# Second layer of a four-layer graph kernel: slot order, tile shapes and the engine of its normalisations

**Profile.** The page is one execution under the profiler, slowest core; times in us unless marked ns, Lnnn a source line. Parts: engine busy times, 40 slices in busy tenths (PEclk is TensorE's granted clock), DMA queues, the critical chain, the costliest instruction groups (busy, mean ns, idle before and its releaser), DMA issues. The chain is left out here.

```text
span 2849.0 us, 59573 instructions
## 1 busy us (share of the span) xinstructions
PE 2723.7 (96%) x23360; PEld 2353.9 (83%) x23360; DVE 2089.8 (73%) x4962; ACT 1142.9 (40%) x2241; POOL 1380.4 (48%) x1255
## 2 busy tenths in 40 slices
PE   8999999999949999999999977999999999999997
PEld 7899888888948888888888866888888888888886
DVE  5788888888855765775775766777887777777776
ACT  2344344434422232232232223444445445555554
POOL 6755755665556655555555553322322223333333
PEclk9999999999979999999999998999999999999998
DMA  5011211211131110110110103011111101212111
GB/s 152 30 51 54 66 63 39 65 52 51 46 117 36 53 31 27 49 31 27 49 36 22 49 12 92 29 46 49 50 49 50 49 26 59 64 49 62 61 50 58
DMA packets 135015, 146.06 MB, mean 51 GB/s; under 512 B 57296, under 2 KB 132688, under 8 KB 134736
## 3 DMA queue, kind: packets, MB, share of 16 engines
q1 hardware_dynamic: 134736, 142.25, 16.4%
HBM read 91.89 MB, written 50.33 MB: 50 GB/s over the span
## 5 line engine op out<-in xcount | busy, mean ns | idle before, releaser
L1135 DVE TENSOR_TENSOR l_val<-l_ring,l_vec 64x384 f32<-64x384 f32 x512 | 284.5, 556 | 75.2 <-PE l_ring L950 68.1
L950 PE MATMUL l_ring<-whi,l_hhi 128*128 128x384 f32 x1152 | 272.7, 345 | 5.8 <-POOL wlo L79 5.8
L950 PE MATMUL l_ring<-wlo,l_hhi 128*128 128x384 f32 x1152 | 263.6, 337 | 0.0
L950 PE MATMUL l_ring<-whi,l_hlo 128*128 128x384 f32 x1152 | 263.5, 336 | 0.0
L1467 PE MATMUL h_ring<-h_hhi,whi 128*128 128x512 f32 x576 | 240.6, 418 | 13.5 <-DVE h_zb L1782 6.6
L680 POOL TENSOR_TENSOR l_hlo<-l_hf,l_hhi 128x512 fp32r<-128x512 f32 x96 | 128.6, 1362 | 255.5 <-DVE l_hhi L477 255.5
L1873 POOL TENSOR_TENSOR h_proba<-h_proba,h_mx 128x512 f32<-128x512 f32 x96 | 100.6, 1048 | 290.3 <-DVE h_mx L1732 290.3
L445 ACT ACTIVATE l_mt<-l_ring 128x512 f32<-128x512 f32 x192 | 115.1, 600 | 291.8 <-PE l_ring L345 291.8
L1467 PE MATMUL h_ring<-h_hlo,whi 128*128 128x512 f32 x576 | 227.9, 396 | 0.0
L1467 PE MATMUL h_ring<-h_hhi,wlo 128*128 128x512 f32 x576 | 227.4, 395 | 0.0
L1873 POOL TENSOR_TENSOR h_probb<-h_probb,h_mx 128x512 f32<-128x512 f32 x96 | 100.2, 1044 | 259.3 <-DVE h_mx L1732 259.3
(11 more groups left out here) (221 smaller groups left out, 6671.4 us busy)
## 6 DMA issues: line engine op xcount, KB each, us to landing
l_hf<-xt SPq DMA_DIRECT2D x16, 864.0 KB, 5.4
l_x<-x SPq DMA_DIRECT2D x16, 768.0 KB, 4.5
h_xa<-x SPq DMA_DIRECT2D x32, 384.0 KB, 5.1
h_xb<-x SPq DMA_DIRECT2D x32, 384.0 KB, 5.2
x<-l_zfa SPq DMA_DIRECT2D x8, 768.0 KB, 3.5
x<-l_zfb SPq DMA_DIRECT2D x8, 768.0 KB, 4.3
l_xa<-x SPq DMA_DIRECT2D x16, 384.0 KB, 3.2
l_xb<-x SPq DMA_DIRECT2D x16, 384.0 KB, 3.1
```

Source lines behind the costliest of these rows:

```text
L950: mm = nc.tensor.matmul(ring[k % RING][:, 0:D], hh[:, c, first:first + P], ww[:, c, :], start=(j == 0), stop=(j == len(terms) - 1))
L1135: ins = nc.vector.tensor_tensor(val[half, (g + b) % GRAPHS, 0:D], ring[k % RING][half, 0:D], bias[half, :], ALU.add)
```

**Timings so far.**

| what | before |
|---|---|
| median of 3 runs | 2851.74 us (2850.05 to 2851.88) |
| profiled execution | 2850.9 us, span 2849.0 us |
| PE busy | 2723.7 us (96%) |
| DVE busy | 2089.8 us (73%) |
| ACT busy | 1142.9 us (40%) |
| POOL busy | 1380.4 us (48%) |
| mean granted clock | 0.984 |
| stretch 1000 to 1700 us (second layer) | PE busy 688.84, DVE 470.34, ACT 199.03, POOL 388.54 of 700 |
| stretch 100 to 700 us (first layer) | PE busy 595.07, DVE 496.62 of 600 |

**Computes.**

```python
x = _layernorm(x + _L0_gnn_ref(x, adj, ...))   # softmax scores h h^T, masked; three projections; two inner passes
x = _layernorm(x + _L1_gnn_ref(x, adj, ...))   # below
x = _layernorm(x + _L2_gnn_ref(x, adj, ...))   # 12 heads, adj as an additive bias, output projection
x = _layernorm(x + _L3_gnn_ref(x, adj, ...))   # 12 heads, adj as a mask

def _L1_gnn_ref(h, adj, W_left, W_right, W_lin, b_lin, ln_a, ln_b):
    adj_tri = jnp.triu(adj, k=1)
    diag_mask = jnp.triu(adj, k=0) - adj_tri
    for l in range(2):
        m_left = jnp.einsum('bsh,oh->bso', h, W_left[l])
        m_right = jnp.einsum('bsh,oh->bso', h, W_right[l])
        u_left = jnp.einsum('bih,bjh->bij', h, m_left) / temper
        u_right = jnp.einsum('bih,bjh->bij', h, m_right) / temper
        u = u_left * adj_tri + u_left * diag_mask + u_right * jnp.swapaxes(adj_tri, 1, 2)
        delta_exp_u = jnp.exp(u) * adj
        attention = delta_exp_u / (jnp.sum(delta_exp_u, axis=2, keepdims=True) + 1e-10)
        h_lin = jnp.einsum('bsh,oh->bso', h, W_lin[l]) + b_lin[l]
        h = jax.nn.relu(_layer_norm(jnp.matmul(attention, h_lin), ln_a[l], ln_b[l]))
    return h
```

**Change tried.** In the second layer the transposes for slot n+1 move ahead of the scores, with two buffers for the turned input and its high and low parts and three for the rows of x. The scores become 32-row outputs of 96 columns, both sides side by side, so that half of each unneeded triangle is left out. The context, so far one 128 by 128 block-diagonal product per tile, becomes one 64 by 64 product per graph, in four banks; the graphs change places between the inner passes, so the adjacency is loaded for each slot. Scale and shift of both normalisations go from VectorE to ScalarE. In the first layer the context takes four banks instead of two. In the last two layers the logits get a buffer of their own, and two VectorE operations on them become one.

```diff
+    XBUFS = 3
+    def from_x(n):
+        return n % 4 < 2
+
+    def group(n):
+        return 2 * (n // 4) + n % 2
+
+    def finished(n):
+
+        if n % 4 == 3:
+            return [(n - 1, 2 * (n // 4))]
+        return [(n - 2, 2 * (n // 4) - 1)] if n >= 4 and n % 4 == 1 else []
+
+    def context_order(n):
+
+        return (0, 1, 2, 3) if n % 4 < 2 else (0, 2, 1, 3)
...
-        hf = sb("hf", [P, KC, RW])
-        hhi = sb("hhi", [P, KC, RW], F32R)
-        hlo = sb("hlo", [P, KC, RW], F32R)
-
-        e = sb("e", [P, T, 2, S] if soft else [P, T, S])
-        dt_ = sb("dt", [P, GRAPHS, S])
+        hf = [sb(f"hf{a}", [P, KC, R]) for a in "ab"]
+        hhi = [sb(f"hhi{a}", [P, KC, R], F32R) for a in "ab"]
+        hlo = [sb(f"hlo{a}", [P, KC, R], F32R) for a in "ab"]
...
+        scores = ctx.enter_context(nc.psum_tensor("l1_scores", [P, 512], F32))
+        cbank = [ctx.enter_context(nc.psum_tensor(f"l1_ctx{k}", [P, 512], F32)) for k in range(3)]
+        context_banks = (*cbank, ring[3])
+
+        def value_bank(n, k):
+            return cbank[2] if k == 3 and from_x(n) else cbank[k % 2]
...
+            def load_adj(n):
+                g, l, a = 2 * (n // 4) + n % 2, n % 4 // 2, n % 2
                 for b in range(2):
+                    for tile, src in ((adjt[a], adjt_d), (adjn[a], adj_d)):
+                        sync.dma_start(tile[S * b:S * b + S, :, :], src[l][b][g]).then_inc(adj_loaded[a], 16)
...
+                if n + 2 < 4 * iters:
+                    sync.wait_ge(mask_done, n + 1)
+                    sync.wait_ge(d_done, n + 1)
+                    load_adj(n + 2)
...
+                        pe.wait_ge(ml_evac, 2 * KC * (n - 1) + (5, 6, 3)[c])
                     for t in range(T):
                         mm = nc.tensor.transpose(ring[c][:, t * P:(t + 1) * P], src[:, t, c * P:(c + 1) * P], sh.ident[:, :])
                     mm.then_inc(t_done, 1)
...
-            def context(n):
-                pe.wait_ge(d_done, n + 1)
-                pe.wait_ge(v_evac, NROW * (n + 1))
-                for t in range(T):
-
-                    pe.wait_ge(c_evac, T * n + max(t - 1, 0))
-                    for b in range(2 if soft else 1):
-                        out = slice(S * b, S * b + S) if soft else slice(0, P)
-                        cols = dt_[:, 2 * t + b, :] if soft else dt_[:, 2 * t:2 * t + 2, :].rearrange("p b i -> p (b i)")
-                        mm = nc.tensor.matmul(cbank[t % 2][out, 0:DV], cols, val[:, 2 * t + b if soft else t, :],
-                                              start=True, stop=True)
-                    mm.then_inc(c_done, 1)
...
-                values(n, w0 + 2, range(0, 2), lambda k: cbank[k % 2], free)
+            def pair_scores(n):
+                pe.wait_ge(cleared, 1)
                 pe.wait_ge(ml_evac, 2 * KC * (n + 1))
-                pe.wait_ge(d_done, n)
-                for w in range(2):
-                    for t in range(T):
-                        for c in range(KC):
-                            for b in range(2):
-                                graph = slice((2 * t + b) * S, (2 * t + b + 1) * S)
-                                mm = nc.tensor.matmul(scores[0][S * b:S * b + S, (w * T + t) * S:(w * T + t + 1) * S],
-                                                      mt[:, w, c, graph], hf[:, c, graph],
-                                                      start=(c == 0), stop=(c == KC - 1))
+                pe.wait_ge(mx_done, n)
+                for t in range(T):
+                    for c in range(KC):
+                        for b in range(2):
+                            for half in range(2):
+                                g, first = 2 * t + b, S * b + Q * half
+                                mm = nc.tensor.matmul(
+                                    scores[first:first + Q, t * P + Q * half:t * P + Q * half + 3 * Q],
+                                    hf[n % 2][:, c, g * S + Q * half:g * S + Q * half + Q],
+                                    sides[:, c, g, :, :, :].rearrange("p h w i -> p (h w i)")[:, Q * half:Q * half + 3 * Q],
+                                    start=(c == 0), stop=(c == KC - 1))
                 mm.then_inc(u_done, 1)
-                values(n, w0 + 2, range(2, 4), lambda k: cbank[k % 2], free)
-                if not (last and s == 3):
-                    transposes(n + 1, 1 - a, s in (0, 3), i + (s == 3))
+
+            def context(n):
+                pe.wait_ge(d_done, n + 1)
+                for p in range(2):
+                    pe.wait_ge(v_evac, NROW * n + 3 + p)
+                    for y in range(2):
+                        for b in range(2):
+                            t, out = (2 * y + p, 2 * p + b) if n % 4 < 2 else (2 * p + y, 2 * b + p)
+                            rows = slice(S * b, S * b + S)
+                            mm = nc.tensor.matmul(context_banks[out][S * y:S * y + S, 0:DV], dt_[rows, t, :],
+                                                  val[rows, t, :], start=True, stop=True)
+                    mm.then_inc(c_done, 1)
+
+            pe.wait_ge(sh.const_in, sh.const_count)
+            transposes(0)
+            for n in range(4 * iters):
+                i, s, last = n // 4, n % 4, n + 1 == 4 * iters
+                w0 = first_weight + 3 * (s // 2)
+                if s % 2 == 0:
+                    pe.wait_ge(sh.w_ready, w0 + 3)
+                projections(n, w0)
+                values(n, SLOT[w0 + 2], range(0, 2))
+                if not last:
+                    transposes(n + 1)
+                pair_scores(n)
+                values(n, SLOT[w0 + 2], range(2, 4))
                 context(n)
...
+            def projections_out(n, ks):
+                for k in ks:
+                    act.wait_ge(ml_done, 2 * KC * n + k + 1)
                     act.wait_ge(u_done, n)
...
+                    nc.scalar.activation(sides[:, k % KC, :, :, 1 - k // KC, :],
+                                         ring[k % RING][:, :].rearrange("p (g h i) -> p g h i", h=2, i=Q), ACT.Copy)\
+                        .then_inc(ml_evac, 1)
+
+            def context_out(n):
+                for k, t in enumerate(context_order(n)):
+                    act.wait_ge(c_done, 2 * n + k // 2 + 1)
+                    act.wait_ge(z0_done, T * n)
+                    nc.scalar.activation(craw[:, t, :], context_banks[t][:, 0:DV], ACT.Copy).then_inc(c_evac, 1)
+
+            def apply(n):
+                a = n % 2
                 act.wait_ge(ab_done, n + 1)
...
                 for t in range(T):
                     nc.scalar.activation(z[a][:, t, :], craw[:, t, 0:D], ACT.Identity, scale=AA[:, t:t + 1],
                                          bias=BB[:, t:t + 1]).then_inc(z0_done, 1)
 
...
+            chunks(0)
+            for n in range(4 * iters):
+                projections_out(n, range(0, 2))
+                if n:
+                    apply(n - 1)
+                projections_out(n, range(2, 2 * KC))
+                if n + 1 < 4 * iters:
+                    chunks(n + 1)
+                for m, g in finished(n):
+                    final_apply(g)
+                act.wait_ge(mx_done, n + 1)
+                nc.scalar.activation(e[:, :, :].rearrange("p t (h i) -> p t h i", h=2), ut[:, :, :, 0, :], ACT.Exp, scale=scale).then_inc(e_done, 1)
+                context_out(n)
+            apply(4 * iters - 1)
+            final_apply(groups - 1)
 
...
+            def one_side(n):
+                i, a = n // 4, n % 2
...
+                dve.wait_ge(mask_done, n + 1)
+                steps.after(nc.vector.tensor_tensor(ut[:, :, :, :, :].rearrange("p t h w i -> p (t h w i)"), scores[:, :],
+                                                    mask[a][:, :, :, :, :].rearrange("p t h w i -> p (t h w i)"), ALU.mult))
+                nc.vector.tensor_tensor(ut[:, :, :, 0, :], ut[:, :, :, 0, :], ut[:, :, :, 1, :], ALU.add).then_inc(mx_done, 1)
+
+            def deltas(n):
+                a = n % 2
+                dve.wait_ge(e_done, n + 1)
+                dve.wait_ge(c_done, 2 * n)
+                nc.vector.tensor_tensor(dt_[:, :, :], e[:, :, :], adjt[a][:, :, :], ALU.mult).then_inc(d_done, 1)
+
+            def normalise(n):
...
+            for n in range(4 * iters):
+                i, s, l = n // 4, n % 4, n % 4 // 2
+                if s == 2:
+                    dve.wait_ge(vec_in[1], 16 * nvec)
+                split_weights(sh, dve, "hi", *weights_of_slot(i, s))
+                for m, g in finished(n):
+                    final_sum(m, g, g % 2)
+                    final_stats(g)
+                values_out(n, l, range(0, 2))
+                for m, g in finished(n):
+                    final_shift(g)
+                if n + 1 < 4 * iters:
+                    high_parts(n + 1)
+                one_side(n)
+                values_out(n, l, [2])
+                deltas(n)
+                values_out(n, l, [3])
+                normalise(n)
...
```

(212 more changed lines are left out.)

386 lines of the change are left out of this document (78 added, 308 removed).

**Predicted.** The prediction took TensorE to bound the kernel. Context 35, scores 10, first layer 4 and logits 1 summed to 50 us off 2852, giving 2802 us, with a range of 2775 to 2835 us.

**Outcome.** Faster: a run takes 2.5% less time than it did.

The changed kernel took 2779.51 us (2777.82 to 2782.03, 4 runs) against 2850.89 us (2848.35 to 2851.88, 4 runs), a ratio of 0.9752 with a 95% interval of 0.9741 to 0.9764: 71.4 us less. The profiled spans are 2849.0 and 2776.0 us.

| stretch | before, us | after, us | difference |
|---|---|---|---|
| start to the second layer's first transposes (the first layer and the handover behind it) | 842.16 | 833.34 | -8.8 |
| first transposes to the last context of the second layer | 850.66 | 789.54 | -61.1 |
| handover to the last two layers | 27.27 | 28.65 | +1.4 |
| last two layers | 1128.91 | 1124.47 | -4.4 |

The account below looks back on a forecast made before the run.

Parts of the forecast that it names:

- TensorE bounds the second layer: Second layer: TensorE is busy 688.84 of 700 us, so a microsecond off a slot's matrix work is worth 32 in total.
- The context: Second layer's context: 16 instructions of 64 by 64, three or four abreast, save 0.9 to 1.3 us a slot, some 35 us.
- The scores: Second layer's scores: still 96 instructions, now of 96 columns, four abreast; 0.3 us less a slot, 10 us in all.
- The earlier transposes: Second layer: transposes start about 15.7 us into the slot, after GpSimd's rows at 14.1; fits with about 1 us left.
- ScalarE's scale and shift: Normalisations: ScalarE replaces 3.06 us of VectorE on the way to GpSimd's longer work, so the earlier transposes just fit.
- The final sums: Second layer, slower case: final sums delay the values by over 1.7 us in a slot, ending at 2865 us; slower, chance 0.05.
- The first layer: First layer's wider context banks: give back at most part of 0.4 us a slot, say 4 us.
- The last two layers: Logits of the last layers, off the path: 1 us.

**Why the prediction was right, and where terms were mis-sized.**

The main cause of the 71 us is the tile shapes of the second layer's scores and context. They leave out array work that the result does not need (the zero half of the context's block-diagonal products, a quarter of the scores' outputs) and still keep four tiles abreast on the matrix array. With both shapes undone and all the rest of the change kept, the kernel took 2839.9 us instead of 2779.51, so the shapes carry 60 us. The forecast was 2802 us, 50 us off, with a range of 2775 to 2835; the measured time lies near the fast end of it.

- **TensorE bounds the second layer, and a microsecond off a slot counts 32 times.** Right: the slot went from 26.29 to 24.06 us, and the layer from 850.66 to 789.54 us. That is 61 us and not 32 times 2.23 us, because 12.3 us of new waits stand against it.
- **The context: 16 products of 64 by 64, three or four abreast, 0.9 to 1.3 us less a slot.** Right: from its start to the next projection it took 1.53 us instead of 2.60. Sixteen instructions at the 0.325 us of one alone would be 5.2 us, so 3.4 ran abreast. Dropping the zero blocks pays only if all four quarters of the array are used: with the graphs kept in place, so that two quarters are used, the same 16 products took 2.74 us and the kernel 2819.56 us. The Trainium skill, "TensorEngine Tiling (Array Packing)", Tiling Modes, lists four tiles for 64 by 64; the trace agrees, with 1.9 abreast on two of them and 3.4 on four. The Trainium skill, "TensorEngine Tiling (Array Packing)", Gotcha 1: PSUM Pressure, says that different row tiles cannot access one PSUM bank at the same time. The kernel with the graphs kept in place had both row halves write different partition halves of one bank, and still ran 1.9 abreast; there the measurement decides.
- **The scores: 0.3 us a slot, as no small tile showed much under 0.031 us an instruction.** The direction was right, and this term was the most mis-sized: 2.11 us instead of 2.95, 0.83 us a slot or 27 us in all before waits, where 10 were counted. I read 0.031 us as a floor of the instruction. It was the time of 64 columns two abreast (an estimated 0.027 us by the 0.325 us for 385 columns). Ninety-six columns alone would be an estimated 0.081 us and took 0.022, 3.7 abreast. The Trainium skill, "TensorEngine Tiling (Array Packing)", Tiling Modes, lists four tiles for 128 by 32, and the trace agrees with 3.7. The new shape computes three quarters of the outputs, and 0.75 x 2.95 us is already 2.21. The shape by itself is worth 19 us: with 64 by 64 scores put back alone the kernel took 2798.79 us. The other 7 us go into the wait for VectorE, which was 5.1 us there.
- **The earlier transposes just fit, with about 1 us left.** Right: the rows were ready 14.25 us into the slot and the transposes could start at 15.66 us. But I took the new order as a mere risk. It is a condition of the gain: with the old order put back alone the kernel took 2805.51 us, since PE then waits 25.3 us for high parts and 7.4 us for low parts that the 2.60 us of the old context had covered. By itself the order brings next to nothing: with the large shapes the new order and ScalarE's normalisations together left the layer at 848.61 us against 850.66.
- **ScalarE's scale and shift takes 3.06 us off the way to GpSimd's work, so that the rows are ready in time.** That reason did not hold: with both normalisations back on VectorE the rows were ready 14.31 us into the slot instead of 14.25, and the transposes waited no more than before. The move pays elsewhere, in VectorE's work ahead of the context: the wait there was 22.6 us instead of 12.3, and the kernel took 2793.17 us. The sum had no term for it. Some 3 us of the profiled difference are two stretches at a lower granted clock.
- **The final sums could delay the values by over 1.7 us in a slot.** They cost 0.79 us in one slot of four, about 6 us. The other half of the 12.3 us was not foreseen: 3.34 and 2.98 us in the second and third slots, behind a conversion of high parts that took 6.14 and 5.78 us beside GpSimd's work on weights, and 2.19 us without it. The sum had no term for these waits, and none for the 0.2 us that projections and the 0.16 us that transposes gave back in a slot; the two about cancel, by luck.
- **The first layer: 4 us, part of 0.4 us a slot.** The row that this rests on shows 0.4 us as the total of one wait, beside 5.9 us of idle time in all, and not as a figure per slot. Still the size was near: from context to next product it took 2.69 us instead of 3.05. Counting a part of it was too low: the second layer starts 8.8 us sooner, and with two context banks put back alone the kernel took 12 us more, 2791.39 us. The last two layers gave 4.4 us where 1 was counted; no run isolates that.

**What to carry to other kernels.**

When contraction and output of a float32 product are 64 wide, lay the data out so that neighbouring products fall into different quarters of the array: moving the graphs was what turned small products into 40 us. Outputs that a mask throws away are worth leaving out where a narrower tile allows it. A step that shrinks uncovers what it hid, so look up what runs beneath it in the timeline and move the producers of the next step ahead in the same change. Then look what the moved work now runs beside. Read an instruction time as columns over tiles abreast before calling it a floor.

**What the runs showed of the hardware that was not expected.**

Products of 32 output rows with 96 columns ran at 0.022 us an instruction, 3.7 abreast, below the 0.031 us of 64 by 64 outputs with a third fewer columns. Products of 64 by 64 on two quarters (2.74 us) were slower than full 128 by 128 products of the same data with half of the stationary tile zero (2.60 us). Products of the two row halves into one bank ran abreast: the next step started 0.75 us after the first of four instructions of 385 columns, where one alone takes 0.325. And VectorE's conversion of three 128 by 512 tiles took 6.14 us while GpSimd worked out low parts of weights (5.45 us), against 2.19 us in a later slot; only the overlap in time is shown.
